# Keys before queries in the opening of a fused decoder block

### What does this kernel compute?

```python
def lora_linear(x, W, b, Bm, Am):               # rank 16, SCALING 0.5
    out = einsum('bld,od->blo', x, W) + b
    upd = einsum('blr,or->blo', einsum('bld,rd->blr', x, Bm), Am)
    return out + SCALING * upd

q = _split(lora_linear(x, Wq, bq, Bq, Aq))      # 16 heads of 16
k = _split(lora_linear(x, Wk, bk, Bk, Ak))
v = _split(lora_linear(x, Wv, bv, Bv, Av))
scores = einsum('bhqd,bhkd->bhqk', q, k) * SCALE
out = einsum('bhqk,bhkd->bhqd', softmax(scores), v)
attn = lora_linear(merge_heads(out), Wo, bo, Bo, Ao)

x = _layernorm(x + attn)

# long convolution, 16 heads of 8 channels; v from x, x1r and x2r both from ctx
kv = vr[:, :, :, None, :] * x2r[:, :, None, :, :]
y = irfft(rfft(kv, n=2 * L) * k_f, n=2 * L)[..., :L] + kv * skip
x = _layernorm(x + einsum('bhijl,bhil->bhjl', y, x1r))

# 8 experts, the top 4 of each token, the gate's softmax giving a factor of one
h = relu(einsum('nd,ehd->neh', xt, w1))
out_all = einsum('neh,eoh->neo', h, w2)
x = _layernorm(x + einsum('nk,nko->no', gs_eff, take_top4(out_all)))
```

### What does the change do?

On the load queue the order Q, K, x of batch 0, wait for K, V and O, x of batch 1 becomes K, x of batch 0, Q, wait for Q, x of batch 1, V and O. The first two chunks are projected in four separate steps (K0, Q0, K1, Q1), each into a bank of its own, with the scores of chunk 0 ahead of Q1; they are evicted in that order. VectorE corrects K before Q. The first half of the first chunk's turned probabilities is copied by VectorE instead of ScalarE, and VectorE corrects O after the first value eviction. There are two warming matmuls instead of three behind the low-rank products.

```diff
-WARM, WARM_ON = 6, 3
+WARM, WARM_ON = 6, 2
...
+        ps_first = [(K, 0, bank[5]), (Q, 0, bank[4]), (K, 1, bank[2]), (Q, 1, bank[3])]
...
-            sp.dma_start(w_sb[:, Q], WT[:, Q]).then_inc(ld_w[Q], 16)
             sp.dma_start(w_sb[:, K], WT[:, K]).then_inc(ld_w[K], 16)
             sp.dma_start(xT_sb[:, 0], xT[0]).then_inc(ld_xT[0], 16)
-            sp.wait_ge(ld_w[K], 16)
+            sp.dma_start(w_sb[:, Q], WT[:, Q]).then_inc(ld_w[Q], 16)
+            sp.wait_ge(ld_w[Q], 16)
+            sp.dma_start(xT_sb[:, 1], xT[1]).then_inc(ld_xT[1], 16)
             sp.dma_start(w_sb[:, V:], WT[:, V:]).then_inc(ld_w[2], 16)
-            sp.dma_start(xT_sb[:, 1], xT[1]).then_inc(ld_xT[1], 16)
...
+            def first_out():
+
+                for i, (mat, c, ps) in enumerate(ps_first):
+                    act.wait_ge(first_done, i + 1)
+                    if mat == K:
+                        nc.scalar.activation(kT[:, 0, c], ps[:, 0:S], ACT.Identity, bias=bqk_sb[:, K, c:c + 1]
+                                             ).then_inc(qk_ready, 1)
+                    else:
+                        nc.scalar.activation(qT[:, 0, c], ps[:, 0:S], ACT.Identity, bias=bq_scaled[:, c:c + 1], scale=SCALE
+                                             ).then_inc(qk_ready, 1)
...
-            qk_out(0)
-            qk_out(1)
+            first_out()
             for n in range(CHUNKS):
                 b, c = n // C, n % C
                 exp(n, 0)
                 if n + 2 < CHUNKS:
                     qk_out(n + 2)
                 exp(n, 1)
-                turned_out(n)
+                if n > 0:
+                    turned_out(n)
...
+            add_lora(K)
             add_lora(Q)
-            add_lora(K)
             dve.wait_ge(ld_mask, 16)
-            dve.wait_ge(qk_ready, 2)
+            dve.wait_ge(qk_ready, 1)
...
-            add_lora(O)
+            dve.wait_ge(turned_done, 1)
+            nc.vector.tensor_copy(probsT[:, 0, 0:GH].rearrange("p r s -> p (r s)"), ps_heads[0][0][:]
+                                  ).then_inc(probsT_ready[0], 1)
             dve.wait_ge(cleared, CLEARED)
             dve.wait_ge(ld_bvo, 16)
             v_out(0, 0)
+            add_lora(O)
...
+            def project_first(i):
+
+                mat, c, ps = ps_first[i]
+                if c == 0:
+                    pe.wait_ge(w_ready, i + 1)
+                for d in range(C):
+                    last = mm(ps[:, 0:S], w_sb[:, mat, d, c * 128:(c + 1) * 128], xT_sb[:, 0, d], start=(d == 0),
+                              stop=(d == C - 1))
+                last.then_inc(first_done, 1)
...
-            project_qk(0)
-            project_qk(1)
+            pe.wait_ge(ld_xT[0], 16)
+            for i in range(3):
+                project_first(i)
             scores(0)
+            project_first(3)
             project_qk(2)
             scores(1)
```

More of the change, by code:

```diff
@@ L170, in program @@
         warm_ready = sem("warm_ready")
+        first_done = sem("first_done")
         qk_done, v_done, qk_ready, v_ready, kM_ready = (
@@ L264, in qk_out @@
                 b, c = m // C, m % C
[L265 to L268, removed]
+                act.wait_ge(qk_done, m - C + 1)
+                nc.scalar.activation(qT[:, b % 2, c], ps_qk[:, 2 * c * S:(2 * c + 1) * S], ACT.Identity,
                                      bias=bq_scaled[:, c:c + 1], scale=SCALE).then_inc(qk_ready, 1)
-                nc.scalar.activation(kT[:, b % 2, c], ps[:, (2 * at + 1) * S:(2 * at + 2) * S], ACT.Identity,
+                nc.scalar.activation(kT[:, b % 2, c], ps_qk[:, (2 * c + 1) * S:(2 * c + 2) * S], ACT.Identity,
                                      bias=bqk_sb[:, K, c:c + 1]).then_inc(qk_ready, 1)
+            def first_out():
[7 more added lines that the diff above has]
+                                             ).then_inc(qk_ready, 1)
             def exp(n, t):
@@ L442, in mask_keys @@
                 b, c = m // C, m % C
-                pool.wait_ge(qk_ready, 2 * m + 2)
+                pool.wait_ge(qk_ready, 2 * m + 2 if m >= C else 2 * m + 1)
                 if m >= 2 * C:
@@ L1055, in project_qk @@
                 b, c = m // C, m % C
-                ps = ps_attn if m == 1 else ps_qk
-                at = c if m > 1 else 0
                 pe.wait_ge(ld_xT[b % XT_BUFS], 16 * (b // XT_BUFS) + 16)
-                if m >= 2:
-                    pe.wait_ge(qk_ready, 2 * m - 2)
+                pe.wait_ge(qk_ready, 2 * m - 2)
                 if m > 2 * C:
@@ L1063, in project_qk @@
                 for mat in (Q, K):
-                    if m == 0:
-                        pe.wait_ge(w_ready, mat + 1)
                     for d in range(C):
-                        last = mm(ps[:, (2 * at + mat) * S:(2 * at + mat + 1) * S], w_sb[:, mat, d, c * 128:(c + 1) * 128],
+                        last = mm(ps_qk[:, (2 * c + mat) * S:(2 * c + mat + 1) * S], w_sb[:, mat, d, c * 128:(c + 1) * 128],
                                   xT_sb[:, b % XT_BUFS, d], start=(d == 0), stop=(d == C - 1))
                 last.then_inc(qk_done, 1)
+            def project_first(i):
[6 more added lines that the diff above has]
+                last.then_inc(first_done, 1)
             def project_v(b):
@@ L1083, in scores @@
                 b, c = n // C, n % C
-                pe.wait_ge(qk_ready, 2 * n + 1)
+                pe.wait_ge(qk_ready, 2 * n + 1 if n >= C else 2 * n + 2)
                 if n == 0:
```

### What did one profiled run look like?

How to read it: one execution, slowest core, us unless ns; L and a number is a source line. 1 busy time by engine, 2 the same in 40 slices (tenths; PEclk the granted TensorE clock), 3 DMA queues, 4 the chain that set the end, 5 groups by cost and what they waited for, 6 DMA issues and landing times.

```text
span 191.2 us, 4283 instructions
## 1 busy us (share of the span) xinstructions
PE 179.7 (94%) x1298; PEld 137.8 (72%) x1298; DVE 151.4 (79%) x356; ACT 110.3 (58%) x443; POOL 123.7 (65%) x183
## 2 busy tenths in 40 slices
PE   7899999999999999899999999899999999899960
PEld 6656677777777777566666565457999999899950
DVE  0463758688888888995999999999799976996883
ACT  3269889998989897862243000045345783555530
POOL 2034353649494949698879999898554567747540
PEclk9999999999999999999999999999999999999998
DMA  4699910310000003302123333310000000101011
GB/s 122 180 337 376 376 49 5 110 29 5 0 2 3 0 5 93 129 27 58 55 84 93 98 110 87 103 62 0 0 3 0 0 5 2 57 3 45 10 55 55
DMA packets 10900, 13.53 MB, mean 71 GB/s; under 512 B 1536, under 2 KB 9856, under 8 KB 10496
## 3 DMA queue, kind: packets, MB, share of 16 engines
q1 hardware_dynamic: 10224, 13.02, 21.1%
q10 hardware_dynamic: 656, 0.27, 0.5%
HBM read 12.24 MB, written 1.05 MB: 69 GB/s over the span
## 4 chain that ended last, share of the span: by engine, by line
PE 68%; DVE 16%; issue 4%; ACT 3%; DMA 2%; POOL 2%; DVEq 2%; SPq 1%; POOLq 0%
PE bank L1094 8%; PE bank L1284 8%; PE bank L1102 7%; PE bank L1286 7%; PE bank L1285 7%; PE bank L1067 7%; DVE z L779 6%; PE bank L1158 5%; DVE vT L788 5%; PE bank L1116 4%; PE bank L1137 3%; PE bank L1078 3%; ACT probs L278 2%; PE bank L1159 2%; DMA xT_sb<-in_xT 2%
## 5 line engine op out<-in xcount | busy, mean ns | idle before, releaser
L278 ACT ACTIVATE probs<-bank,bound 128x128 f32<-128x128 f32 x128 | 45.6, 384 | 6.7 <-DVE bound L722 6.1
L1158 PE MATMUL bank<-kv,toep_sb 128*128 128x512 f32 x64 | 33.1, 598 | 0.8 <-DVE z L779 0.8
L493 POOL TENSOR_TENSOR kv<-vT,ctx_c 128x512 f32<-128x512 f32 (+1 forms) x32 | 33.5, 1074 | 0.0
L607 POOL TENSOR_TENSOR hT_lo<-probs,hT_hi 128x256 fp32r<-128x256 f32 x32 | 23.4, 741 | 13.9 <-PE bank L1286 7.4
L447 POOL TENSOR_TENSOR kM<-kT,const_sb 128x512 f32<-128x512 f32 x15 | 15.8, 1053 | 25.4 <-ACT kT L270 25.4
L722 DVE TENSOR_REDUCE bound<-bank 128x4 f32<-128x512 f32 x32 | 20.6, 686 | 13.6 <-PE bank L1094 13.6
L278 ACT ACTIVATION_READ_ACCUMULATOR probs<-bank,bound 128x1 f32 x128 | 28.6, 224 | 0.0
L966 DVE SCALAR_TENSOR_TENSOR x_sb<-bank,weight,x_sb 128x256 f32<-128x256 f32 x58 | 24.5, 476 | 4.2 <-PE bank L1286 4.2
L1159 PEld LDWEIGHTS bank<-kv,toep_sb 128*128 128x128 f32 x64 | 12.2, 190 | 15.3 <-issue 15.3
L779 DVE TENSOR_TENSOR z<-bank,ctx_c 128x512 f32<-128x512 f32 x32 | 21.2, 684 | 1.3 <-PE bank L1159 0.3
L399 ACT ACTIVATE probs<-bank 128x256 f32<-128x256 f32 x32 | 12.2, 380 | 16.7 <-PE bank L1286 16.6
(11 more groups left out here) (121 smaller groups left out, 417.1 us busy)
## 6 DMA issues: line engine op xcount, KB each, us to landing
toep_sb<-in_toep SPq DMA_DIRECT2D x32, 128.0 KB, 2.0
ffn_sb<-in_ffnT SPq DMA_DIRECT2D x2, 1024.0 KB, 9.0
xT_sb<-in_xT SPq DMA_DIRECT2D x8, 128.0 KB, 5.7
x_sb<-in_x SPq DMA_DIRECT2D x1, 1024.0 KB, 7.5
ctx_r<-in_ctx_rows SPq DMA_DIRECT2D x1, 1024.0 KB, 9.6
ctx_c<-in_ctx_cols SPq DMA_DIRECT2D x1, 1024.0 KB, 12.4
out<-x SPq DMA_DIRECT2D x7, 128.0 KB, 1.7
w_sb<-in_WT SPq DMA_DIRECT2D x2, 256.0 KB, 4.3
```

Source lines behind the costliest of these rows:

```text
L278: ins = nc.scalar.activation(probs[:, c, t, r * S:(r + 1) * S], ps_heads[c][t][:, r * S:(r + 1) * S], ACT.Exp, bias=bound[:, c, t, r:r + 1 ...
L493: nc.gpsimd.tensor_tensor(kv[:, slot].rearrange("p (m j i) -> p m j i", i=CH, j=CH), at(vT).unsqueeze(2).to_broadcast(shape), at(ctx_c).un ...
L1158: mm(ps_conv[slot][:], near, kv[:, slot], start=True, stop=False)
```

### How long did it take before?

| what | value |
|---|---|
| median of 3 runs | 193.56 us (193.46 to 195.04) |
| profiled execution, its own time | 193.25 us |
| its span in the trace | 191.2 us |
| PE busy | 179.7 us (94%) |
| DVE busy | 151.4 us (79%) |
| POOL busy | 123.7 us (65%) |
| ACT busy | 110.3 us (58%) |
| chain that ended last | PE 68%, DVE 16%, ACT 3%, DMA 2% |

### What was expected?

The prediction took one dependent chain to bound the kernel up to about 21 us, then TensorE. Its terms, 1.1 - 0.15 = 0.95 us gained (at most 1.5), gave 192.6 us, range 191.8 to 193.5.

### Did it help?

The kernel needs nearly the same time, 0.44% less.

The changed kernel took 193.19 us (median of 13 runs, 192.64 to 193.41) beside 193.85 us of the kernel before (13 runs). The ratio is 0.9956, 95% interval 0.9939 to 0.9973, so 0.85 us faster with an interval of 0.5 to 1.2 us. The medians alone stand 0.66 us apart (0.9966). Three of the 13 runs before took 195.0 to 195.4 us, the other ten 193.3 to 194.0.

What follows compares the result with a forecast made beforehand.

Steps and rivals of the forecast that it cites:

- Bound and direction: Whole kernel: one dependent chain binds until about 21 us, then TensorE runs almost without a gap; the change makes it faster.
- the sum: Whole kernel: 1.1 - 0.15 = 0.95 us gained, at most 1.5 if less work on ScalarE counts too.
- The main term: Opening: keys of chunk 0 pass first, so scores start about 8.5 us instead of 9.61, 1.1 us earlier.
- The term given back: ScalarE in the opening: the last query eviction now stands ahead of the first exponentials, costing about 0.15 us.
- The second batch's earlier load brings little: Load of the second x batch: little gain, as TensorE was busy with scores until 10.74 and went on at 10.77.
- ScalarE's relief: First copy of turned probabilities leaves ScalarE: should add little, as TensorE's own order is the next link after 14.94 us.
- The other side: Late value and output weights and VectorE's longer queue hold chunk 2's scores past 17.72 us: a loss, about 194.2 us.
- Undiminished to the end: From about 21 us on: whatever the opening saves passes whole to the kernel's end, as TensorE works almost without a gap.

### Why was the prediction right, and where its steps were off?

The main cause: the first scores need only one masked key chunk and its queries, and the change lets the keys through first. In the changed kernel and in four variants that kept this order and let the bias come first, the first scores began 2.95 us after the first weight correction, each to the hundredth; in the kernel before it was 3.74, and with everything of the change but the keys' order 3.75. The keys' order is a bundle here (correction, separate passes and evictions, scores ahead of the last query pass), and no run takes these apart. How much of the gain reaches TensorE's dense stretch hangs on a second part, the earlier load of the second x batch. With that load put back behind the value and output weights, 0.10 us (only the keys' order) and 0.35 us (all the rest of the change kept) of the changed kernel's 0.56 were left there, and both kernels had the ratio 0.9984 (0.9963 to 1.0005 and 0.9972 to 0.9995), beside 0.9956 of the changed kernel; the traces show the wait, the times alone hardly separate it. Without the keys' order that load is worth nothing that the runs can measure (0.9995, interval 0.9978 to 1.0012).

- **Bound and direction right, the closeness of the sum in part luck.** The forecast was 192.6 us within 191.8 to 193.5, and 0.95 us gained, because one dependent chain rules until about 21 us and a saving in it passes to the end. Measured: 193.19 us, ratio 0.9956 (0.9939 to 0.9973), that is 0.5 to 1.2 us with 0.85 in the middle. But the traces show only 0.56 us at the end of that chain, and two variants with both parts gained about 0.6 us (0.9970, with copy, output correction and warming as before) and 0.5 us (0.9972, with the first three loads as before). Without the three runs of the kernel before at 195.0 to 195.4 us, the medians stand 0.56 us apart.
- **The main term, 1.1 us, too large.** First scores were forecast 1.1 us earlier; counted from the first correction, which begins at a different moment in each execution, they came 0.79 us earlier. Most of the missing 0.32 us is the first key pass: forecast as a quarter of 16 passes in a row (0.53), it took 0.70 us to its end when it stood alone, and with the handover before it 0.83 instead of 0.65. The key eviction with its handover took 0.49 instead of 0.4, and the rest is 0.05.
- **The term given back, 0.15 us, a little small.** The last query eviction ahead of the first exponentials lengthened the way from first scores to the turning of the second half from 5.33 to 5.54 us: 0.21. So 0.79 - 0.21 = 0.58 us should be left; the trace has 0.56 at the first turning of chunk 2 (15.29 to 14.73 after the first correction).
- **"The second batch's earlier load brings little", wrong.** It was read from the old trace, where TensorE was busy with scores until 10.74 us and the batch landed at about the same moment. Two things moved. The changed order frees TensorE earlier, by 0.14 us in the kernel with only the keys' order. And the load queue now waits for the query weights behind the first batch instead of the key weights ahead of it, so in its old place the second batch is issued at 7.06 instead of 6.72 us, and its projection starts at 11.23 instead of 10.77. The second is the larger part, 0.46 of 0.60 us more idle time; the forecast counted neither.
- **ScalarE's relief, right.** The forecast gave it little. With the copy back on ScalarE, the output correction and the warming as before, the interval to chunk 2 was still 14.73 us.
- **The other side did not come.** A loss through late value weights and VectorE's longer queue was feared, at about 194.2 us, for which no sum was given. The value weights did become tight: VectorE waited 0.35 us for them in the changed kernel, and in one variant they landed at 12.47 us and stood in the chain, without making up for the gain.
- **Undiminished to the end, not shown.** The two profiled executions stand 0.30 us apart at chunk 2 (21.16 and 20.86), 0.25 at a convolution pass near 123 us and 0.16 at the last normalization. Their own times differ by only 0.11 us. Of the 0.56 us counted from the first correction, 0.26 is missing because the changed kernel began that correction later, as its 2 KB bias load landed later; why 0.19 more is lost behind chunk 2 is not shown. One pair of traces would have shown a fraction of what 13 runs each show. Rows of the chain of waits, before and then after:

```profile
123.58 1.13 PE bank L1158 x2
...
188.74 0.32 DVEq L61
```

```profile
123.33 1.13 PE bank L1177 x2
...
188.58 0.32 DVEq L61
```

### What carries over to other kernels?

Ask what the first consumer really needs, and let that alone through first: here one matrix and one chunk ahead of the other three pairs gave 0.79 us at the first scores. Then recompute every load: when the new order of the queue and its waits lets it be issued, when it lands, and when it is now needed. A load that lands just in time has no room: here one moved wait on the queue and a slightly earlier need made TensorE idle for 0.6 us until the load moved too. And where executions begin at different moments, measure from a common first event: it made 0.56 us visible in two traces whose totals differ by 0.11. Such an interval leaves out what the change does to that event itself.

### What did the runs show of the hardware that was not expected?

The same opening loads land at quite different moments from one execution to the next. In seven of the traces the scaling of the query bias waits for nothing but its 2 KB load, issued at 1.35 or 1.36 us; it began between 5.33 and 6.17 us. Two of these kernels have the same loads up to that point and ran on one chip: 5.33 us with the second batch ahead of the value weights and 5.86 with it behind them, a load issued only later. The first correction, which also waits for weights and low-rank products, began between 5.62 and 6.34 us over all eight, a spread of the size of the change's gain.

What stands ahead on the queue shows clearly: the second batch, 128 KB, took 2.0 to 2.1 us to land in the five traces where it was issued right ahead of the 512 KB of value and output weights, and 4.0 to 4.1 us in the three where it was issued right behind them.

The small bias load seems slow because of when it is sent rather than how large it is: it took 4.4 us to land among the large ones, while 8 KB of gate weights, issued at 37.4 us, took 2.0. DMA issues of the kernel before, first 60 us (size, median us to landing):

```profile
bqk_sb<-in_bqk ACTq DMA_DIRECT2D x1, 2.0 KB, 4.4
...
wg_sb<-in_wgT SPq DMA_DIRECT2D x1, 8.0 KB, 2.0
```

The two stand on different queues and no run changed only the load around them. The Trainium skill, page "DMA: Bandwidth & Descriptors", section "Latency and other measured facts", puts memory access at 0.2 us on average and 2 us at high load, and says that it makes up most of a transfer's fixed cost. The trace agrees in direction; its difference, 2.4 us, is somewhat more than that.
